# Cross-attention keys and queries: projected with tokens in rows, laid out by transfers through DRAM

### Which function is being tuned?

```python
def _L1_xattn_ref(q, k, v, wq, wk, wv, wo, autoregressive_mask):
    B, S, E, H = (2, 256, 128, 16)
    HD = E // H
    scale = 1.0 / np.sqrt(HD).astype(np.float32)
    qp = (q @ wq.T).reshape(-1, H, S, HD)      # rows of 128 values, re-read as problems of 256 x 8
    kp = (k @ wk.T).reshape(-1, H, S, HD)
    vp = (v @ wv.T).reshape(-1, H, S, HD)
    scores = jnp.einsum('bhqd,bhkd->bhqk', qp, kp) * scale
    causal = jnp.tril(jnp.ones((S, S), dtype=bool))
    scores = jnp.where(causal, scores, jnp.float32(-1000000000.0))
    attn = jax.nn.softmax(scores, axis=-1)
    out = jnp.einsum('bhqk,bhkd->bhqd', attn, vp).reshape(-1, S, E)
    return out @ wo.T
...
x = x + _L0_ffn_ref(_layernorm(x, axis=-1), ...)                     # stage c of the kernel
x = x + _L1_attn_ref(_layernorm(x, axis=-1), ...)                    # stage d
x = x + _L1_xattn_ref(_layernorm(x, axis=-1), ctx_1024, ctx_1024, ...)   # stage e
x = x + _L1_ffn_ref(_layernorm(x, axis=-1), ...)                     # stage f
```

### Which lines change?

The projection weights lose their padding and stand in the order of a head's dimensions. Keys are projected together with the values, tokens in rows (one 256-column matmul for each tile of 128 tokens), into `k_tm`, stored to a DRAM tensor ordered by dimension, with two rows of ones stored beside them, and loaded into KT in four transfers after stage c's last store. Queries are projected four matmuls to a chunk into `q_tm`, stored to DRAM in four transfers and loaded into QT in four. QT's two rooms are zeroed whole, one by GpSimd and one by VectorE. The order of problems within a batch changes (`problem_of`). The loads of `w3` move ahead of the queries' stores in the queue, and the first two steps' scores come after the last queries.

```diff
-        aw = sb("aw", [P, 2 * QG * OW + 2 * D])
-        awq = aw[:, 0:QG * OW].rearrange("p (g m) -> p g m", m=OW)
-        awk = aw[:, QG * OW:2 * QG * OW].rearrange("p (g m) -> p g m", m=OW)
-        awv = aw[:, 2 * QG * OW:2 * QG * OW + D]
-        awo = aw[:, 2 * QG * OW + D:]
+        aw = sb("aw", [P, 4 * D])
+        awq, awkv, awo = aw[:, 0:D], aw[:, D:3 * D], aw[:, 3 * D:]
...
+        g_room = sb("g_room", [P, 9, S])
+        g_i, g_f, g_n, g_l, g_e, g_cs, g_b, g_g, g_m = (g_room[0:R, k, :] for k in range(9))
...
+        k_tm = sel_room[:, 4 * CW:8 * CW].rearrange("p (b i d) -> p b i d", i=2, d=D)
+        q_tm = g_room[:, 0:8, :].rearrange("p k s -> p (k s)")
...
+        k_d = nc.dram_tensor("key_dims", (AD + 2, T, P, QG), F32, kind="Internal").ap()
+        q_d = nc.dram_tensor("query_dims", (AD, T, P, QG), F32, kind="Internal").ap()
...
+        def problem_of(n):
+
+            t, left = divmod(n, 2 * OG)
+            h, j = divmod(left, OG)
+            return 2 * OG * t + 2 * j + h
...
+            sp.dma_start(k_d[AD:].rearrange("d t p g -> (d t p g)").rearrange("(p k x) -> p k x", p=P, x=P),
+                         ones[:].unsqueeze(1).to_broadcast([P, 2 * T * QG // P, P])).then_inc(e_kvd, 16)
             for b in range(B):
                 sp.wait_ge(e_kvc, b + 1)
                 sp.dma_start(v_d[b].rearrange("i p d -> p i d"), v_tm[:, b]).then_inc(e_kvd, 16)
-
+                for i in range(2):
+                    sp.dma_start(k_d[0:AD, 2 * b + i].rearrange("d p g -> p d g"),
+                                 k_tm[:, b, i].rearrange("p (d g) -> p d g", g=QG)).then_inc(e_kvd, 16)
...
-            sp.wait_ge(e_kvd, 16 * B)
+            sp.wait_ge(e_kvd, 16 * (B + 1 + T))
...
+            for j in range(OG):
+                sp.dma_start(KT[OW * j:OW * j + AD + 2].rearrange("d (t h) s -> d t (h s)", t=T),
+                             k_d[:, :, OW * j:OW * (j + 1), :].rearrange("d t u g -> d t (u g)")).then_inc(e_keys, 16)
+            sp.dma_start(w3, w3_in).then_inc(s_w3, 16)
+            sp.wait_ge(e_fill, 2)
+            sp.wait_ge(c_yc, C_GROUPS + 1)
+            for c in range(C):
+                sp.wait_ge(e_qc, c + 1)
+                for i in range(CT):
+                    sp.dma_start(q_d[:, c * CT + i].rearrange("d p g -> p d g"),
+                                 q_tm[:, c * CW + i * D:c * CW + (i + 1) * D].rearrange("p (d g) -> p d g", g=QG)).then_inc(e_qd, 16)
+                sp.wait_ge(e_qd, 16 * CT * (c + 1))
+                slots = slice(BC * NA // OG * (c % 2), BC * NA // OG * (c % 2 + 1))
+                for j in range(OG):
+                    sp.dma_start(QT[c // 2][OW * j:OW * j + AD, slots].rearrange("d (t h) s -> d t (h s)", t=CT),
+                                 q_d[:, c * CT:(c + 1) * CT, OW * j:OW * (j + 1), :].rearrange("d t u g -> d t (u g)")).then_inc(e_queries[c], 16)
             sp.wait_ge(d_add, C)
             sp.dma_start(w12, w12_in).then_inc(s_w12, 16)
-            sp.wait_ge(e_kt, 4 * C)
-            sp.dma_start(w3, w3_in).then_inc(s_w3, 16)
...
+            pool.wait_ge(c_cnt, T)
+            pool.memset(sel_room[:], 0.0).then_inc(e_fill, 1)
...
-                act.activation(v_tm[:, b].rearrange("p i d -> p (i d)"), ps[KV_BANK[b % 4]][:, 0:2 * D], ACT.Copy).then_inc(e_kvc, 1)
+                kv = ps[KV_BANK[b % 4]][:].rearrange("p (i j d) -> p i j d", i=2, j=2)
+                act.activation(k_tm[:, b], kv[:, :, 0, :], ACT.Copy)
+                act.activation(v_tm[:, b], kv[:, :, 1, :], ACT.Copy).then_inc(e_kvc, 1)
...
-            def copy_keys(k):
-                c, q = divmod(k, 4)
-                act.wait_ge(e_kt, k + 1)
-                src, _, parts = spread(ps[6 + k % 2], c, q)
-                slots = slice(BC * NA // OG * c, BC * NA // OG * (c + 1))
-                act.activation(KT[:, slots, :].rearrange("p m (t g) -> p m t g", g=QG)[:, :, :, parts], src,
-                               ACT.Identity, bias=col("one_row")).then_inc(e_ktc, 1)
-
-            for k in range(KEYS_FIRST):
-                copy_keys(k)
...
-            def copy_queries(c, q):
-                k = 4 * c + q
-                act.wait_ge(e_q, k + 1)
-                src, slots, parts = spread(ps[6 + k % 2], c % 2, q)
-                act.activation(QT[c // 2][:, slots, :].rearrange("p m (t g) -> p m t g", g=QG)[:, :, :, parts], src, ACT.Copy).then_inc(e_qc, 1)
+            def copy_queries(c):
+                act.wait_ge(e_q, c + 1)
+                act.activation(q_tm[:, c * CW:(c + 1) * CW], ps[6 + c % 2][:], ACT.Copy).then_inc(e_qc, 1)
...
-                if c < C - 1:
-                    for i in range(2):
-                        copy_keys(KEYS_FIRST + 2 * c + i)
             for c in range(C):
                 d_copy(4, c)
-                for q in range(4):
-                    copy_queries(c, q)
+                copy_queries(c)
...
-                    last = pe.matmul(ps[KV_BANK[b % 4]][:, i * D:(i + 1) * D], ctxT[:, t * P:(t + 1) * P], awv, start=True, stop=True)
+                    last = pe.matmul(ps[KV_BANK[b % 4]][:, 2 * i * D:2 * (i + 1) * D], ctxT[:, t * P:(t + 1) * P], awkv, start=True, stop=True)
...
-            def by_head(w, moving, c, q, bank):
-
-                tokens = moving[:, c * CW:(c + 1) * CW].rearrange("p (m j t) -> p j m t", j=OG, t=NA)
-                for g in range(4 * q, 4 * q + 4):
-                    for j in range(OG):
-                        last = pe.matmul(bank[OW * j:OW * (j + 1), (g - 4 * q) * P:(g - 4 * q + 1) * P], w[:, g, :], tokens[:, j], start=True, stop=True)
-                return last
-
             pe.wait_ge(c_yc, C_GROUPS)
-            def keys(k):
-                c, q = divmod(k, 4)
-                if k >= 2:
-                    pe.wait_ge(e_ktc, k - 1)
-                by_head(awk, ctxT, c, q, ps[6 + k % 2]).then_inc(e_kt, 1)
-
-            for k in range(KEYS_FIRST):
-                keys(k)
-
-            def queries(c, q):
-                k = 4 * c + q
-                if q == 0:
-                    pe.wait_ge(xnt_ready, D_AT[4, c] + 1)
-                if k < 2:
-                    pe.wait_ge(e_ktc, 4 * C - 1 + k)
-                else:
-                    pe.wait_ge(e_qc, k - 1)
-                by_head(awq, XNT[0], c, q, ps[6 + k % 2]).then_inc(e_q, 1)
+
+            def queries(c):
+                pe.wait_ge(xnt_ready, D_AT[4, c] + 1)
+                if c >= 2:
+                    pe.wait_ge(e_qc, c - 1)
+                for i in range(CT):
+                    t = c * CT + i
+                    last = pe.matmul(ps[6 + c % 2][:, i * D:(i + 1) * D], XNT[0][:, t * P:(t + 1) * P], awq, start=True, stop=True)
+                last.then_inc(e_q, 1)
...
+            queries_seen = [0]
+
             def first_pass(u):
-                if u == 0:
-                    pe.wait_ge(d_add, C - 1)
-                    pe.wait_ge(e_qc, 2 * C)
-                else:
+                if u >= 1:
                     pe.wait_ge(e_max, u)
                 for n in problems_of(u):
                     mask(ps[n % 3])
+                if problems_of(u)[-1] >= queries_seen[0] * BC * NA:
+                    pe.wait_ge(e_queries[queries_seen[0]], 16 * OG)
+                    queries_seen[0] += 1
...
                 d_turn_norm(3, c)
                 for k in range(3):
                     d_project(c, k)
-                if c < C - 1:
-                    for i in range(2):
-                        keys(KEYS_FIRST + 2 * c + i)
                 if c >= 1:
                     d_output(c - 1)
             for c in range(C):
                 d_turn_norm(4, c)
-                for q in range(4):
-                    queries(c, q)
+                queries(c)
                 if c == 0:
                     d_output(C - 1)
-                elif c < C - 1:
-                    first_pass(c - 1)
-            pe.wait_ge(e_qc, 4 * C)
+            pe.wait_ge(d_add, C)
+            pe.wait_ge(e_keys, 16 * OG)
+            for u in range(2):
+                first_pass(u)
+            pe.wait_ge(e_qc, C)
...
-                            w = v_room[:, (2 * n + i) * (AD + 1):(2 * n + i) * (AD + 1) + OW]
+                            at = (2 * problem_of(n) + i) * (AD + 1)
+                            w = v_room[:, at:at + OW]
...
-                            dve.wait_ge(e_kvd, 16 * B)
+                            dve.wait_ge(e_kvd, 16 * (B + 1 + T))
...
+            dve.memset(h_room[:], 0.0).then_inc(c_yc, 1)
...
-                    dst = Os[:, b % 2, 2 * a:2 * (a + OG), :].rearrange("p (a i) d -> p i a d", i=2)
+                    first = problem_of(g * OG) % NA
+                    dst = Os[:, b % 2].rearrange("p (a i) d -> p i a d", i=2)[:, :, first:first + 2 * OG - 1:2, :]
...
+    def by_dim(w):
+        return w.reshape(D, QG, AD).transpose(0, 2, 1).reshape(D, D)
```

(53 more changed lines are left out.)

### What does the profiler show before the change?

The page is one execution under the profiler, slowest core; times in us unless marked ns, Lnnn a source line. Parts: engine busy times, 40 slices in busy tenths (PEclk is TensorE's granted clock), DMA queues, the critical chain, the costliest instruction groups (busy, mean ns, idle before and its releaser), DMA issues.

```text
span 609.2 us, 13830 instructions
## 1 busy us (share of the span) xinstructions
PE 489.8 (80%) x4946; PEld 383.4 (63%) x4950; DVE 355.2 (58%) x1169; ACT 250.1 (41%) x548; POOL 244.0 (40%) x342
## 2 busy tenths in 40 slices
PE   3786988776899978778899998999676576999940
PEld 1355877654788976457566666676444476999940
DVE  3754589785366741664366667566643566566671
ACT  5736645405655627654243433333223223232310
POOL 5437477244771515110033333233247150437422
PEclk9988999666999989989999999999856698899985
DMA  9998000003298201005001110111002520326222
GB/s 294 229 351 231 1 2 1 2 9 91 69 123 108 73 24 50 2 3 209 2 1 20 10 19 10 19 19 19 1 20 51 125 62 18 111 82 161 71 87 60
DMA packets 120930, 43.27 MB, mean 71 GB/s; under 512 B 77224, under 2 KB 118080, under 8 KB 120128
## 3 DMA queue, kind: packets, MB, share of 16 engines
q1 hardware_dynamic: 117136, 34.84, 24.7%
q0 software_dynamic: 3584, 7.35, 4.5%
q10 hardware_dynamic: 144, 0.20, 0.2%
HBM read 25.19 MB, written 17.18 MB: 70 GB/s over the span
## 4 chain that ended last, share of the span: by engine, by line
PE 62%; DVE 16%; ACT 7%; issue 6%; POOL 3%; DMA 3%; DVEq 0%; SPq 0%; POOLq 0%; ACTq 0%
PE bank L1624 7%; PE bank L1387 5%; PE bank L1442 5%; PE bank L1375 5%; PE bank L1485 4%; PE bank L1640 4%; PE bank L1547 3%; PE bank L1533 3%; DVE first_max_of L2136 3%; PE bank L1468 3%; PE bank L1427 2%; PE bank L1275 2%; PE bank L1334 2%; PE bank L1259 2%; PE bank L1488 1%
## 5 line engine op out<-in xcount | busy, mean ns | idle before, releaser
L832 POOL TENSOR_SCALAR_AFFINE_SELECT score_room<-score_room 128x256 f32<-128x256 f32 x128 | 48.0, 407 | 125.0 <-ACT score_room L1069 124.9
L1069 ACT ACTIVATE score_room<-bank 128x1152 f32<-128x1152 f32 (+1 forms) x43 | 48.3, 1122 | 105.3 <-PE bank L1536 105.3
L1624 PE MATMUL bank<-sel_room 128*128 128x128 f32 x424 | 60.5, 288 | 0.9 <-issue 0.4
L1624 PEld LDWEIGHTS bank<-sel_room 128*128 128x128 f32 x424 | 54.3, 201 | 3.5 <-issue 1.9
L2123 DVE TENSOR_REDUCE first_max_of<-bank 128x3 f32<-128x384 f32 (+1 forms) x43 | 23.9, 556 | 51.6 <-PE bank L1488 51.6
L854 POOL DMA_INDIRECT w_room<-part_outputs,f_rows x32 | 31.3, 979 | 41.4 <-DMA part_outputs<-sel_room 32.5
L846 POOL DMA_INDIRECT part_rows<-XN,f_rows x32 | 31.4, 981 | 38.1 <-DVE f_rows L2086 29.9
L1003 ACT ACTIVATE h_room<-bank,scan_room 128x128 f32<-128x128 f32 x120 | 34.2, 366 | 29.2 <-PE bank L1375 28.5
L1113 ACT ACTIVATE h_room<-bank 128x256 f32<-128x256 f32 x53 | 20.3, 383 | 54.5 <-PE bank L1624 54.5
L1640 PE MATMUL bank<-ctxT,h_room 128*128 x212 | 34.9, 288 | 7.6 <-DVE h_room L2190 7.1
L2136 DVE TENSOR_REDUCE first_max_of<-bank 128x3 f32<-128x768 f32 (+1 forms) x43 | 40.6, 943 | 0.0
(11 more groups left out here) (312 smaller groups left out, 1156.6 us busy)
## 6 DMA issues: line engine op xcount, KB each, us to landing
w_room<-in_w SPq DMA_DIRECT2D x2, 2048.0 KB, 11.6
part_outputs<-sel_room SPq DMA_DIRECT2D x11, 256.0 KB, 2.3
scan_room<-in_w SPq DMA_DIRECT2D x1, 2048.0 KB, 7.6
slot_rows<-OV SPq DMA_DIRECT2D x2, 960.0 KB, 17.2
part_rows<-OV SPq DMA_DIRECT2D x2, 960.0 KB, 9.6
score_room<-slot_rows SPq DMA_DIRECT2D x6, 256.0 KB, 3.9
slot_outputs<-XNT SPq DMA_DIRECT2D x6, 256.0 KB, 2.7
w_room<-part_rows SPq DMA_DIRECT2D x6, 256.0 KB, 4.4
```

What stands on the lines that cost most here:

```text
L832: last = pool.affine_select(cells, cells, [[0, 2], [1, P]], ALU.is_ge, 0.0, base=0, channel_multiplier=-1)
L1069: act.activation(pT[:, v % RING, 0:n, :], banks(3, n)[:, :, 0:CUT], ACT.Exp, scale=-float(AD) ** -0.5).then_inc(e_p, 1)
L1624: last = pe.matmul(ps[n % 2][:, k * P:(k + 1) * P], w12_now[:, n % 2, k * P:(k + 1) * P], turned, start=True, stop=True)
```

### What were the times without the change?

| | before |
|---|---|
| times of three runs, us | 608.55, 606.30, 605.94 |
| the profiled execution: its own time, us | 610.93 |
| its span, us | 609.2 |
| TensorE busy, us (share of the span) | 489.8 (80%) |
| VectorE / ScalarE / GpSimd busy, us | 355.2 / 250.1 / 244.0 |
| moved by DMA, MB | 43.27 |
| share of the chain that ended last, TensorE | 62% |

### What happened to the run time?

Run time went up by 1.5%.

The kernel became slower: 617.2 us (median of four runs, 613.2 to 619.3) beside 607.3 us of the kernel before (median of four runs), a ratio of 1.0146 with a 95% interval of 1.0099 to 1.0192. The forecast was 590 us, 581 to 602.

The account below looks back on a forecast made before the run. From stage c's end to the attention's loop, TensorE and ScalarE handing over keys and queries were taken as the bound. Minus 22 us, against costs of 3, 2 and 1, gave minus 16: 590 us, 581 to 602.

Parts of the forecast that it names:

- the 6 us of costs: Set against the 22 us gain: 3 us for loading KT and w3, perhaps 2 for wider key-and-value work, 1 for TensorE's clock.
- The loads beside the gathers: KT and w3 load while the gathers run; 3 us given, as w3's megabyte alone had taken 10.9 us.
- The stretch behind the gathers: VectorE takes chunk 2 at 236.8 us, chunk 3 near 244; last normalised tokens near 264, attention's loop at about 270.
- the clock: TensorE waking at a lower granted clock, put at a cost of 1 us.
- The other way to the loop: First queries through DRAM before the attention's loop: a store of 4096 small runs plus a load, about 8 us, arriving near 266.
- The wider projection ahead of stage b: Wider key-and-value matmuls and a second ScalarE copy ahead of stage b, put at perhaps 2 us.
- The way to slower that the forecast named: Keys' sixteen stores queue at up to 4.7 us each, 75 us, stalling stage b: some 615 us; chance of slower 0.06.

### Why was the prediction wrong?

The mechanism was half right. The keys and queries did leave TensorE's and ScalarE's path, and the stretch from the first use of chunk 2 to the attention's loop shrank from 55.4 to 44.5 us. The forecast failed on what was put in their place. By its sum the loop would begin at 276 us, which is 270 and the 6 us of costs; it began at 296.1. Of these 20 us, 8 are the delay of the gathers, 10 the stretch behind them and under 2 the later end of stage c.

**The loads beside the gathers, given 3 us, cost 11.2: the main cause.** The forecast took the price of what would move beside the gathers from a load of w3's megabyte that had landed in 10.9 us, and gave the shape of KT's loads no price of its own. The gathers of the third chunk landed 13.8 us after the last of them was issued, and VectorE took that chunk 20.6 us after stage c's last copy instead of 9.4. With w3 moved away alone the gap stayed 20.6 us and the kernel took 612.9 us. With the four loads of KT held back as well until the gathers had landed, the gap was 9.3 us and the kernel took 601.2 us, 1.2% less than before instead of 1.5% more. The 11.7 us between these two kernels come from the place of the four loads alone. The same 1.31 MB loaded at the same place over 128 partitions left the gap at 9.3 us and moved at 312 GB/s, while the loads of KT, 2 KB runs into ten partitions at a time, move at 66 GB/s and so take about five times as long. A slow load that nobody waits for thus set the path, through the transfers that it slowed.

Why that shape is so slow, and how it holds up the gathers, is only partly seen. While the KT loads ran almost alone the mean share of the 16 DMA engines was 0.67, or 10.7 engines, beside 0.97 for the load over 128 partitions. For a full share that makes 66 / 0.67 = 99 GB/s beside 312 / 0.97 = 322, so the busy engines also moved less each; why was not tried. With w3 moved away the mean share beside the gathers was 0.67 to 0.77, and they landed as late as at 0.93 to 1.09. The Trainium skill's page "DMA: Bandwidth & Descriptors", section "Why a DMA increments its semaphore by 16 and not by 1", says that a transfer issued from a hardware queue is spread over the largest number of engines, up to 16, that divides the slowest dimension of both sides; for ten rows that is ten, and the trace's 10.7 is near it.

**The stretch behind the gathers, put at 33 us and 1 for the clock, was 44.5.** Its first steps came out: chunk 3 was taken 7 us after chunk 2, and the next layer's first normalised tokens were there 17 us after chunk 2's first use, both as forecast. The last ones came after 31.6 us instead of 27, and from there to the loop it took 12.8 us instead of 6: transposes, the fourth chunk's queries and the scores of two steps. With the change TensorE's own fourth queries, at 287.5 to 289.6 us, were the last thing before the first scores, and not the queries' transfers.

What the forecast undersized on this way is TensorE's clock. With the change TensorE had nothing to do for 16.9 us, and the clock stood at half from 244 to 264 us and in parts later. On the chain from chunk 2 to the loop the matmuls take 10.3 us longer than the same groups at 2.4 GHz: the projections 5.50 and 4.44 us instead of 2.84, the queries of three chunks some 2.05 us each instead of 1.17, and less in the others. This is an estimate, summed over the rows of the chain, and the most that the clock can have cost: at 2.4 GHz another wait might have come last. Part of it came with the late gathers: in two kernels with the gathers undisturbed the same sum is 4.3 and 8.4 us. Filling TensorE's idle time with useless matmuls restored the clock but won nothing, since those matmuls added 8.6 us to the same chain; so no run shows the clock's cost by itself.

The other way to the loop, the queries' through DRAM, was put at 8 us from the stores of the attention's rows at 4.7, and is longer too. Matmuls, copy, issue and landing of four stores, issue and landing of four loads took 14.4 us in a kernel where they were the last thing waited for, and 18.4 in the one with the loads of KT held back; in both, the loads of KT, some 20 us at 66 GB/s by estimate, were then still moving. So in the kernels with the gathers undisturbed the loop began at 280.1 to 283.8 us where it stood at 292.2: moving the keys and queries brought it forward by 8 to 12 us, not 22.

**The wider projection ahead of stage b, given 2 us, cost 3 to 5.** In the profiled executions stage b's first exponential came at 66.7 us instead of 60.6; with the keys' projection left out it came at 61.4, 3.0 to 5.3 us sooner than in the kernels that have it, and the whole kernel took 610.5 us with the gathers still held up.

**One thing was not seen ahead, and cost nothing that could be measured.** GpSimd's zeroing of the queries' room, 3.52 us, ran while VectorE copied an expert's weights, and that copy took 3.33 us instead of 0.43. The Trainium skill's page "SBUF — State Buffer", section "Who interferes with whom", says that a VectorE copy in a two-port mode and GpSimd contend for a shared pair of ports, which whoever issues first holds for its whole instruction while the other is blocked. The trace agrees: the copy was issued second, at 221.17 against 220.70 us, and ended at 224.50 us, 0.28 us behind the zeroing. With the zeroing moved behind the gathers the copy was back at 0.43 us, and the kernel as fast as without that move.

**The way to slower that the forecast named did not come.** The keys' sixteen stores, feared to take 75 us and to stall stage b, were issued within 15.2 us and landed in 2.8 us each (median). Stage b's exponentials take 48.9 us from the first to the last in both kernels. The danger was in the loads of the same data, not in its stores. That this way's price, some 615 us, lies near the measured 617.2 is chance.

### What carries over to other kernels?

Price a transfer by its shape: a load into a few partitions can take several times as long as its bytes suggest, here five times. A transfer with slack still costs time when it runs beside one that has none, so issue it behind the gathers that the next stage waits for, and look at what it then runs beside. A busy share of the DMA engines below 1 does not say that the transfers beside it are undisturbed. When a layout moves from an engine to a trip through DRAM, count issue and landing of every leg, not one landing time.

### What did the runs show of the hardware?

- 1.31 MB from DRAM into SBUF moved at 312 GB/s over 128 partitions and at 66 GB/s in 2 KB runs into ten partitions at a time, with the engines' mean share at 0.97 and 0.67 (stretches of 4 us, the first with gathers beside the load).
- Four gathers of 64 KB each landed 13.7 us after the last issue beside the load into ten partitions, with the engines' mean share at 0.67 to 0.77, and 2.5 us without it or beside the load of as many bytes over 128 partitions.
- A VectorE copy of 128x512 float32 took 3.33 us beside a GpSimd memset of 3.52 us, and 0.43 us without it.
- With TensorE idle from 239.3 us on, the granted clock stood at 1.00 from 240 to 244 us and at 0.52 from 244 to 248, and it stayed at 1.00 to 272 us when useless matmuls filled such gaps.
